# A fused Mamba and FFN block: every engine's list put in a new order

**Profiler page.** The page is one execution under the profiler, slowest core; times in us unless marked ns, Lnnn a source line. Parts: engine busy times, 40 slices in busy tenths (PEclk is TensorE's granted clock), DMA queues, the critical chain, the costliest instruction groups (busy, mean ns, idle before and its releaser), DMA issues.

```text
span 2898.5 us, 46798 instructions
## 1 busy us (share of the span) xinstructions
PE 2240.9 (77%) x11396; PEld 1386.7 (48%) x11396; DVE 2021.0 (70%) x4590; ACT 1836.6 (63%) x2995; POOL 1734.5 (60%) x2822
## 2 busy tenths in 40 slices
PE   1577887887877787887887887787887887888776
PEld 0434454554544454454554554454454444555444
DVE  1377776777767676776767767676776767777784
ACT  1666665666666665675666666666675666676673
POOL 1656665666666565665666666565665656666434
PEclk9689998888998888998989888888998988998899
DMA  4322222122122122122122122122122222122210
GB/s 94 64 44 46 44 42 54 43 40 55 42 40 55 41 41 55 41 41 53 43 40 55 42 40 55 40 42 55 41 41 53 44 40 54 43 41 51 46 32 8
DMA packets 96222, 133.30 MB, mean 46 GB/s; under 512 B 16781, under 2 KB 92301, under 8 KB 92622
## 3 DMA queue, kind: packets, MB, share of 16 engines
q1 hardware_dynamic: 96078, 131.93, 23.5%
HBM read 71.59 MB, written 58.72 MB: 45 GB/s over the span
## 4 chain that ended last, share of the span: by engine, by line
PE 33%; ACT 21%; DVE 20%; issue 19%; POOL 3%; DVEq 1%; SPq 1%; DMA 0%; ACTq 0%; POOLq 0%
DVE ah L695 8%; PE G L340 7%; DVE X L700 6%; PE X L323 6%; ACT dA L505 6%; PE E L316 5%; PE G L348 3%; PE G L458 3%; PE Y L332 3%; ACT L481 3%; ACT L545 3%; ACT dA L498 2%; POOL zt L831 2%; PE Y L390 2%; DVE hid L793 2%
## 5 line engine op out<-in xcount | busy, mean ns | idle before, releaser
L498 ACT ACTIVATE dA<-E 128x1024 f32<-128x1024 f32 x512 | 522.6, 1021 | 802.3 <-PE E L316 541.4
L323 PE MATMUL X<-rw,selX 96*128 96x512 bf16 x1024 | 436.8, 427 | 543.0 <-DVE ah L695 529.9
L700 DVE SCALAR_TENSOR_TENSOR X<-X,bs,ah 128x512 f32<-128x512 f32 (+1 forms) x1344 | 807.4, 621 | 23.9 <-PE X L323 6.2
L695 DVE TENSOR_TENSOR ah<-X,dA 128x512 f32<-128x512 f32 (+1 forms) x1344 | 723.6, 557 | 123.9 <-issue 57.7
L505 ACT ACTIVATE dA<-dA 128x1024 f32<-128x1024 f32 x512 | 539.7, 1054 | 5.1
L323 PEld LDWEIGHTS X<-rw,selX 96*128 96x128 bf16 x1024 | 105.2, 103 | 848.8 <-DVE ah L695 784.6
L831 POOL TENSOR_SCALAR zt<-hid,turn 128x128 f32<-128x128 f32 x512 | 190.7, 373 | 446.9 <-ACT hid L598 376.5
L340 PEld LDWEIGHTS G<-x1T,wf 128*128 128x128 f32 x2048 | 364.5, 254 | 77.4 <-issue 62.3
L340 PE MATMUL G<-x1T,wf 128*128 128x128 f32 x2048 | 361.1, 336 | 2.9 <-DVE hid L793 2.5
L316 PE MATMUL E<-rw,selE 96*128 96x512 bf16 x1024 | 349.0, 427 | 3.9 <-ACT dA L498 2.5
L865 POOL TENSOR_TENSOR x1b<-x,b_bc 128x256 f32<-128x256 f32 x64 | 46.3, 724 | 448.8 <-DVE x L773 448.8
(11 more groups left out here) (141 smaller groups left out, 3575.3 us busy)
## 6 DMA issues: line engine op xcount, KB each, us to landing
row_store<-parts SPq DMA_DIRECT2D x384, 128.0 KB, 2.3
rw<-row_store SPq DMA_DIRECT2D x192, 256.0 KB, 6.5
xn<-in_x SPq DMA_DIRECT2D x256, 32.0 KB
xk<-in_x SPq DMA_DIRECT2D x256, 32.0 KB
out<-ot SPq DMA_DIRECT2D x256, 32.0 KB
wf<-in_w SPq DMA_DIRECT2D x2, 1024.0 KB
rw<-a_parts SPq DMA_DIRECT2D x6, 256.0 KB, 9.6
win<-in_w_in SPq DMA_DIRECT2D x1, 1024.0 KB
```

Of the source, the lines that this page charges most:

```text
L323: T.matmul(X[t % 2][:, :], selX[0:ROWS, :], rw[0:ROWS, j.slot(k, 2), strip(t), :], start=True, stop=True).then_inc(s_xb, 1)
L498: S.activation(flat(dA[:, t % ASTEPS:t % ASTEPS + 2, :]), E[:, :], ACT.Exp).then_inc(s_p1, 1)
L695: V.tensor_tensor(ah[:, t % ASTEPS, c], X[(t - 1) % 2][:, c], dA[:, t % ASTEPS, c], MUL).then_inc(s_ah, n)
L700: V.scalar_tensor_tensor(X[t % 2][:, c], X[t % 2][:, c], bs[:, j.slot(0, RING), t:t + 1], ah[:, t % ASTEPS, c], MUL, ADD).then_inc(s_h, n)
```

**Old kernel.**

| what | value |
|---|---|
| time, median of 3 runs (lowest to highest) | 2903.21 us (2901.11 to 2903.91) |
| profiled execution, its time and its span | 2900.31 us, 2898.5 us |
| TensorE matmul, weight load busy | 2240.9 us (77%), 1386.7 us (48%) |
| VectorE busy | 2021.0 us (70%) |
| ScalarE, GpSimd busy | 1836.6 us (63%), 1734.5 us (60%) |
| mean granted TensorE clock | 0.885 |
| chain that ended last | PE 33%, ACT 21%, DVE 20%, issue 19% |

**Computes.**

```python
def mamba(x):                                   # I = 512, N = 16, K = 4, R = 64
    hs, gate = split(x @ in_proj.T)             # 512 + 512
    u  = silu(conv1d_depthwise(hs, K) + conv_b)
    dt, Bm, Cm = (rmsnorm(part) for part in split(u @ x_proj.T))   # 64, 16, 16
    dt = softplus(dt @ dt_proj.T + dt_proj_b)
    h_t = exp(dt_t * A) * h_{t-1} + (dt_t * u_t) * Bm_t            # over 1024 positions
    y  = (h . Cm + u * D) * silu(gate)
    return y @ out_proj.T
def ffn(x):                                     # 256 -> 1024 -> 256
    hidden = x @ W1 + b1
    q = hidden + amp * sin(theta + 0.1 * hidden)
    return relu(q) @ W2 + b2
x = layernorm(x + mamba(x)); x = layernorm(x + ffn(x))
```

**Modification.** The same instructions are put in another order on every engine. in_proj is made for tile j+6 (its transpose for j+7) and the convolution for j+5; FFN down, the second layer norm and the store run one tile later. The gate goes to bank G2 in place of Y, the transposed v to G2 in place of G0, x_proj to the start of G0. One ScalarE copy is new (`xd`, out of G0), the convolution ends in a buffer of its own (`cu`), and `dtk` has one slot in place of two. The tables show the step t and tile of the main items, before and after.

| TensorE item | before | after |
|---|---|---|
| c_products 3, 0, 1, 2 | 1, 6, 10, 13 | 0, 5, 10, 14 |
| gate | 3, 4 into Y | 1, 2 into G2 |
| dt_proj | 12 (j+3) | 2 (j+2) |
| transpose u | 0 (j+2) | 6 (j+2) |
| transpose v, out_proj | 3; 5, 6 | 6; 8, 9 |
| x_proj, small transposes (j+3) | 6, 10 | 9, 15 |
| in_proj | 8, 9 (j+5) | 10, 11 (j+6) |
| FFN up | 12, 13, 15 (j-1), 0 (j-2) | 3, 4, 7, 8 (j-2) |
| FFN down (j-3) | 2 to 5, two blocks each | 13, 14, 15, blocks 3, 3, 2 |

The core of the diff; the other moves have the same form.

```diff
+        cu = sb("cu", [P, MI, P])
+        xd = sb("xd", [P, XW])
-        dtk = sb("dtk", [P, 2, I])
+        dtk = sb("dtk", [P, I])
...
+                    if t in (1, 2) and j.on(0):
...
+                        last = T.matmul(G2[:, :], xkT[:, k, :], win[:, k, I:2 * I], start=(k == 0), stop=(k == 1))
...
+                    if t in (13, 14, 15) and j.on(-3):
...
+                        ffn_down(j, -3, ((0, 1, 2), (3, 4, 5), (6, 7))[t - 13])
...
-                    if t == 7 and j.on(3):
+                    if t == 10 and j.on(3):
                         act.wait_ge(s_xd, j.count(3))
                         act.wait_ge(s_red, j.count(2))
-                        S.activation(xd2[:, :], G0[:, 256:256 + XW], ACT.Square).then_inc(s_sq, 1)
+                        act.wait_ge(s_l, j.count(2))
+                        S.copy(xd[:, :], G0[:, 0:XW])
+                        S.activation(xd2[:, :], G0[:, 0:XW], ACT.Square).then_inc(s_sq, 1)
...
             def mid(j, t):
-                if t == 0 and j.on(2):
+                if t == 8 and j.on(2):
                     dve.wait_ge(s_uT, j.count(2))
...
-                if t == 10 and j.on(3):
-                    dve.wait_ge(s_fs, j.count(3))
+                if t == 1 and j.on(2):
+                    dve.wait_ge(s_fs, j.count(2))
...
-                if t == 8 and j.on(3):
+                if t == 12 and j.on(3):
                     dve.wait_ge(s_sq, j.count(3))
...
-                if t == 14 and j.on(3):
-                    dve.wait_ge(s_sp, j.count(3))
+                if t == 5 and j.on(2):
+                    dve.wait_ge(s_sp, j.count(2))
...
-                if t == 6 and j.on(-3):
-                    dve.wait_ge(s_w2, j.count(-3))
+                if t == 1 and j.on(-4):
+                    dve.wait_ge(s_w2, j.count(-4))
```

More of the change, by code:

```diff
@@ L260, in body @@
             def body(j):
[L261 to L266, removed]
                 if j.on(1):
@@ L274, in body @@
                                       row_store[slot, q].rearrange("v b t i -> (v b) t i")).then_inc(m_rows[slot], 16)
+                if j.on(7):
+                    sp_.wait_ge(s_xT, j.count(5))
+                    slot = j.slot(7, 2)
+                    for i in range(4):
+                        sp_.dma_start(xn[32 * i:32 * (i + 1), slot, :], x_t[bass.ds(j.tile(7), 1), i, :, :, :]
+                                      .rearrange("n h b c -> (n h) b c")).then_inc(m_xn[slot], 16)
                 if j.on(2):
@@ L367, in body @@
                         exponents(j, 1, t + LEAD - TS)
-                    if t == 0 and j.on(2):
+                    if t == 0 and j.on(-1):
+                        c_products(j, -1, 3)
+                    if t in (1, 2) and j.on(0):
+                        if t == 1:
+                            pe.wait_ge(s_xkTe, j.count(0))
+                            pe.wait_ge(s_x1Te, j.count(-2))
+                        k = t - 1
+                        last = T.matmul(G2[:, :], xkT[:, k, :], win[:, k, I:2 * I], start=(k == 0), stop=(k == 1))
+                        if t == 2:
+                            last.then_inc(s_gate, 1)
+                    if t == 2 and j.on(2):
+                        pe.wait_ge(s_fse, j.count(2))
+                        T.matmul(G0[:, :], dtT[:, :], wdt[:, :], start=True, stop=True).then_inc(s_dtp, 1)
+                    if t in (3, 4) and j.on(-2):
+                        if t == 3:
+                            pe.wait_ge(s_x1Te, j.count(-2))
+                            pe.wait_ge(s_r2, j.count(-4))
+                        m = 2 * (t - 3)
+                        last = up(G1[:, P * m:P * (m + 2)], wf1, 0, m, m + 2, x1T)
+                        if t == 4:
+                            last.then_inc(s_hm, 1)
+                    if t == 5 and j.on(0):
+                        pe.wait_ge(s_v, j.count(-1))
+                        c_products(j, 0, 0)
+                    if t == 6 and j.on(2):
                         pe.wait_ge(s_dt, j.count(2))
@@ L373, in body @@
                         last.then_inc(s_uT, 1)
[L374 to L381, removed]
+                    if t == 6 and j.on(-1):
+                        pe.wait_ge(s_v, j.count(-1))
+                        pe.wait_ge(s_sg, min_tile(j, 0, 1))
+                        for m in range(MI):
+                            last = T.transpose(G2[:, P * m:P * (m + 1)], v[:, P * m:P * (m + 1)], ident)
+                        last.then_inc(s_vT, 1)
@@ new lines, in body @@
+                    if t in (7, 8) and j.on(-2):
+                        if t == 7:
+                            pe.wait_ge(s_hidA, j.count(-2))
+                        m = 2 * (t - 7)
+                        last = up(G1[:, P * m:P * (m + 2)], wf1, 0, m + 4, m + 6, x1T)
+                        if t == 8:
+                            last.then_inc(s_hm, 1)
+                    if t in (8, 9) and j.on(-1):
+                        pe.wait_ge(s_vTe, j.count(-1))
+                        out_proj(j, (0, 1) if t == 8 else (2, 3))
@@ new lines, in body @@
+                    if t == 9 and j.on(3):
+                        pe.wait_ge(s_u, j.count(3))
+                        pe.wait_ge(s_x, j.count(2))
+                        for m in range(MI):
+                            last = T.matmul(G0[:, 0:XW], u[:, j.slot(3, RING), m, :], wx[:, m, :],
+                                            start=(m == 0), stop=(m == MI - 1))
+                        last.then_inc(s_xd, 1)
+                    if t in (10, 11) and j.on(6):
+                        if t == 10:
+                            pe.wait_ge(s_xTe, j.count(6))
+                            pe.wait_ge(s_hidB, j.count(-2))
+                        m = 2 * (t - 10)
+                        last = up(G1[:, P * m:P * (m + 2)], win, 0, m, m + 2, xT)
+                        if t == 11:
+                            last.then_inc(s_hs, 1)
@@ new lines, in body @@
+                    if t == 10 and j.on(0):
+                        c_products(j, 0, 1)
+                    if t == 11 and j.on(0):
+                        for m in range(MI):
+                            T.matmul(Y[:, P * m:P * (m + 1)],
+                                     u[:, j.slot(0, RING), m, :], diagD[:, m, :], start=False, stop=False)
+                    if t == 12 and j.on(7):
+                        pe.wait_ge(s_r1, j.count(-1))
+                        slot = j.slot(7, 2)
+                        pe.wait_ge(m_xn[slot], j.uses(7, 2) * (16 * 4))
@@ L384, in body @@
                         last.then_inc(s_xT, 1)
[L385 to L431, removed]
@@ L432, in body @@
-                    if t == 8 and j.on(1):
-                        pe.wait_ge(s_r1, j.count(-1))
-                        pe.wait_ge(s_gate, j.count(0))
+                    if t == 12 and j.on(0):
+                        pe.wait_ge(s_cbp, j.count(0))
+                        T.matmul(Y[:, :], cbp[:, :], xt[:, j.slot(0, RING), :], start=False, stop=False).then_inc(s_cbm, 1)
+                    if t == 12 and j.on(1):
+                        pe.wait_ge(s_sq, min_tile(j, 3, 1))
                         slot = j.slot(1, RING)
@@ L437, in body @@
                         for k in range(MH):
-                            last = T.transpose(G2[:, P * k:P * (k + 1)], xk[:, slot, P * k:P * (k + 1)], ident)
+                            last = T.transpose(G0[:, P * k:P * (k + 1)], xk[:, slot, P * k:P * (k + 1)], ident)
                         last.then_inc(s_xkT, 1)
[L440 to L444, removed]
-                    if t == 10 and j.on(3):
+                    if t in (13, 14, 15) and j.on(-3):
+                        if t == 13:
+                            pe.wait_ge(s_act, j.count(-3))
+                            pe.wait_ge(s_hidB, min_tile(j, -2, 1))
+                            pe.wait_ge(s_hse, min_tile(j, 6, 1))
+                        ffn_down(j, -3, ((0, 1, 2), (3, 4, 5), (6, 7))[t - 13])
+                    if t == 14 and j.on(0):
+                        c_products(j, 0, 2)
+                    if t == 15 and j.on(3):
                         pe.wait_ge(s_l, j.count(3))
+                        pe.wait_ge(s_xkTe, min_tile(j, 1, 1))
                         T.transpose(G0[:, 256:384], lc[:, :], ident)
@@ L455, in body @@
                         last.then_inc(s_x1T, 1)
[L456 to L470, removed]
             iterations(pe, body)
@@ L522, in body @@
                         decays(j, 1, t + LEAD - 1 - TS)
[L523 to L532, removed]
-                        S.copy(parts[:, 1, 0, :], xt[:, j.slot(2, RING), :]).then_inc(s_x0, 1)
-                    if t == 3 and j.on(5):
-                        act.wait_ge(s_xT, j.count(5))
-                        act.wait_ge(s_hs, j.count(4))
-                        S.copy(flat(xT[:, :, :]), G2[:, 0:H]).then_inc(s_xTe, 1)
-                    if t == 4 and j.on(-1):
-                        act.wait_ge(s_vT, j.count(-1))
```

(161 more changed lines are left out.)

128 lines of the change are left out of this document (29 added, 99 removed).

**Effect.** The kernel now needs 8.1% less time.

The kernel after takes 2668.34 us (median of 4 runs, 2667.2 to 2669.91), the kernel before beside it 2902.64 us: a ratio of 0.9193, 95% interval 0.9177 to 0.9209, or 234.3 us less. The profiled span goes from 2898.5 to 2668.1 us.

A forecast was written before the change was run, and what follows sets the result against it. The VectorE scan, sixteen dependent steps per tile in list order with waits at side work between them, was taken to set the end. 2903 - 224 - 15 + 15 = 2679, taken as 2690 us, range 2570 to 2840.

The forecast's parts named there:

- The waits vanish: Five VectorE waits at side work between scan steps, 603.3 us, 560.4 without one ramp wait: most of 560 should vanish.
- 60% of the waits come back as waits of the scan for spreads and decays: Of the 560 us of VectorE waits, 60% return as scan waits for TensorE spreads and ScalarE decays; 224 us gained.
- the net term: The gain in VectorE's list left after the returning waits: 560 x 0.4 = 224 us.
- TensorE's order: TensorE's heavy steps still cluster at steps 8 to 11 and 13 to 15, so not all is gained; no separate size.
- The clock: Steadier TensorE work keeps its granted clock at 2.4 GHz more often: an estimated 15 us gained.
- One more tile at the ends: One more tile of run-in costs an estimated 15 us.
- The way to the slower side: New lists delay a rate or spread at steps 3 to 4 and 12 to 15: net 2 us per tile, 3031 us; 0.13.

**Why the prediction was right, and where its sum was not.**

The forecast was 2690 us, range 2570 to 2840; the kernel took 2668.34 us. The main cause is the one that it named: VectorE carries the scan and, in the same list, side work that waited for ScalarE and TensorE, and the new order sets these consumers about two steps behind their producers. VectorE was idle for 409.9 us less; 179.5 us of that were lost again in longer instructions.

**The waits vanish: right, and shown.** Five waits of VectorE (the reduce of the squares, the copy of the transposed dt, its product with the transposed u, the FFN residual and the softplus clamp) fell from 603.3 to 76.6 us. With these five consumers alone put back behind their producers, and all other lists as after, the kernel took 3135.77 us, 467 us more; with the reduce alone put back, 2793.96 us, 126 us more, at a granted clock of 0.958 against 0.949. In the old order, distance for only three of them gained nothing: 2951.18 us, as the scan then waited 172.7 us for the rows that TensorE spreads into its bank, where it was 6.2, and the rounding of the FFN's sine argument (`kr`) 103.7 us for GpSimd, where it was 30.9. So neither the new order of the other lists nor distance for these three alone gains anything; all five in the old order were not tried.

**60% of the waits come back as waits of the scan for spreads and decays: wrong.** It is this step that failed. Those waits were 4.7 and 2.2 us after. What came back was something the prediction did not name: the same VectorE instructions were busy for 179.5 us more. The normalised dt (`dtn`), moved from PSUM to an SBUF copy, went from 274 to 1581 ns, the masked B (`lb`) likewise from 340 to 822, and half of the ReLU and half of the rounding, moved in the list, from 429 to 1162 and from 417 to 756. In 58 of 64 tiles `dtn` started under one GpSimd instruction (`zt`) and ended 0.05 to 0.06 us after it. With `dtn`, `lb` and the masked C read from PSUM again, and the ScalarE copy that fed them left out, the kernel took 2504.35 us, 164 us less than the changed kernel: VectorE was busy for 109.3 us less, and 58 of the 64 `dtn` still started under `zt` but took 272 ns. Another 48.5 of the 164 us stand in the gaps where the loop over four tiles turns, for which there is no explanation.

The rest of what came back, 117 us net, is idle time. Its largest parts: the second layer norm's output `ot` waited 74.4 us for ScalarE in place of 5.0, `ah`, the first instruction of a scan step, 30.9 for TensorE's C products in place of 1.1, and the gaps where the loop turns took 81.9 us in place of 57.7. That the net term (224 us forecast, 234.3 measured in all) fits is luck: 336 us were to come back in one form, and 296 came back in others.

The Trainium skill, page "SBUF — State Buffer", section "Who interferes with whom", says that VectorE's second pair of SBUF ports is the one that GpSimd uses, held exclusively for a whole instruction; that a `tensor_scalar` in a two-port mode contends with GpSimd for it, and an instruction with two SBUF inputs with a GpSimd instruction that reads SBUF; and that whichever issues second is blocked. This case's trace agrees: `dtn` (a TENSOR_SCALAR) from SBUF at 1581 ns and `lb` (two SBUF inputs with its mask) at 822 ns, against 272 and 338 ns from PSUM at the same place. Whether `dtn` ran in such a mode, and that it is this port and no other resource, was not isolated here beyond that.

**TensorE's order: partly.** The prediction saw heavy steps of TensorE clustering and expected them to cost the scan. With what TensorE spreads over two or three steps folded into one, the kernel took 2722.13 us, 54 us more, at a clock of 0.907 in place of 0.949; so the even spread helps, together with its clock. The clusters that remain cost the scan 4.7 us of waits for spreads and 30.9 us of `ah` for the C products.

**The clock: right in direction, its size not settled.** 15 us were estimated. With filler matmuls in the old kernel the granted clock rose from 0.885 to 0.937 and the time fell by 19.5 us, but the gaps where the loop turns grew by 28.8 us in that run and one wait for TensorE by 29.6, so this is not the clock's worth by itself. The changed kernel had 0.949. In both kernels the stretch with the lower clock follows one in which TensorE was partly idle (1.08 of 4 us busy before, 2.17 of 4 after). TensorE's busy time fell by 167.0 us; how much of that was on the path no run shows. The Trainium skill, page "TensorE: Matmul & The Clock Gate", section "HAM oscillation — how this bites in real kernels", tells of a clock that falls again after each idle gap; both traces agree, with the busy times just given.

**One more tile at the ends: right in size, not in place.** 15 us were estimated, for the run-in. The first new state of the scan starts at 125.6 us before and 126.5 after; from the start of its last to the end it is 2898.5 - 2853.0 = 45.5 us before and 2668.1 - 2611.6 = 56.5 after. That is 11.9 us in all, and 11.0 of it at the end.

**The way to the slower side did not come about**: no rate or spread was held up for long at steps 3 to 4 or 12 to 15, as the scan's waits for spreads and decays were 4.7 and 2.2 us over all steps.

One reading was slightly off and carries nothing in the sum: a tile was put at 44.6 us, and twelve turns of the loop in the old trace, 457.8 to 2371.8 us for 44 tiles, give 43.5.

**What to carry to other kernels.**

Where one in-order list carries a dependent chain, price every side instruction in it by its wait, and give it a step or two behind its producer. Look at the other engines' lists at once: here distance for three consumers in the old order (2951.18 us, slower than before) only handed the wait on, and the new order with the consumers put back was slower still (3135.77 us). When such a move gives an operand a new home, ask what else uses that memory: leaving three operands in PSUM, without the copy that they had been given, was worth 164 us here. After a reordering compare the mean duration of each group as well as its waits.

**What the runs showed of the hardware.**

A VectorE instruction on 128 x 64 elements took 1581 ns in the mean with its input in SBUF and 272 ns with it in PSUM, at one place in the list, while GpSimd worked beside it. The profile counts the hold-up as busy time: VectorE's busy time rose from 2021.0 to 2200.5 us with the same 4590 instructions. Which instruction is hit follows the alignment of the two lists: with two reduces moved, `dtn` took 298 ns and the first layer norm's output 1915 ns in place of 533. Where VectorE's loop over four tiles turned, its list stood still for 4.2 to 5.2 us before, 6.5 to 7.1 after and 2.5 to 3.3 with the three operands in PSUM; the cause is open. Four filler products per tile went with a fall of TensorE's busy time from 2240.9 to 2200.1 us, as the granted clock was 0.937 in place of 0.885.
